# A two-layer graph network: the last aggregation takes in the layer normalization and sums its weights on VectorE; the first output projection gets x tile by tile on SyncE's queue

## What was changed

In `from_turned` with x (layer 0): x and the bias row no longer come in one load each on GpSimd's queue; SyncE's queue loads the bias and x's first tile after the first weights, and each other tile of x behind the pieces of its node tile. VectorE's sums for the next attention vectors (L502, fed by GpSimd's queue) start three tiles later. In `from_turned` without x: scores are spread a tile earlier, maxima are taken in tiles 4 to 6, and the rows u and v are made, stored and loaded back (`uv_next`) inside this block.

In `aggregate_last`: the rounding of h moves from GpSimd to ScalarE and VectorE; TensorE no longer multiplies every weight by a column of ones (10 of 55 products a step): VectorE adds the steps' weights (`add`) and TensorE sums them once per part. The rounded weights have room for ten steps. In the second part TensorE finishes the first three tiles together, then tile by tile; each group is normalized and stored as it ends. `normalize` isn't called there any more.

```diff
...
+        FIRST_SUMS = 3
+        SUMS_OVER = 2 * NT - FIRST_SUMS
...
+            if x is not None:
+                dma_in_two(sp, b_row[:], bias.rearrange("(o f) -> o f", o=1).broadcast_to([T, D]), bias_in)
+                dma_in_two(sp, out_rows[:, 0, :], rows_of(x)[:, 0, :], x_in[0])
...
             for half in range(2):
                 for t in range(1 - half, NT):
                     for kh in range(2):
                         load_f(half, t, kh)
-                    if extra and half and t == 4:
+                    if x is not None and half == 0:
+                        dma_in_two(sp, out_rows[:, t, :], rows_of(x)[:, t, :], x_in[t])
+                    if extra and half and t == 3:
...
+                for kind in range(2):
+                    dma_in_two(sp, uv_next[:, kind, :], core.uv_rows[kind, 0:NT, :].rearrange("(o t) p -> o (t p)", o=1)
+                               .broadcast_to([T, N]), uv_in)
+                sp.wait_ge(uv_in, 64)
...
                 pool.wait_ge(hi_done, PARTS - 2)
-                pool.dma_start(out_rows[:], rows_of(x)).then_inc(small_in, 16)
-                pool.dma_start(b_row[:], bias.rearrange("(o f) -> o f", o=1).broadcast_to([T, D])).then_inc(small_in, 16)
                 weighed.loads(pool, lambda n: w1[n // KD * 2:n // KD * 2 + 2, n % KD * 128:(n % KD + 1) * 128, :].rearrange("u p c -> p u c"),
...
-                        wait_apart(dve, small_in, 32)
+                        dve.wait_ge(bias_in, 32)
+                    if half == 0:
+                        dve.wait_ge(x_in[t], 32)
...
-                        for n in range(weighed.chunks * (half * NT + t) // (2 * NT), weighed.chunks * (half * NT + t + 1) // (2 * NT)):
+                        at = half * NT + t - FIRST_SUMS
+                        for n in range(weighed.chunks * max(at, 0) // SUMS_OVER, weighed.chunks * max(at + 1, 0) // SUMS_OVER):
...
-                    if extra and half and t == 3:
+                    if extra and half and t == 2:
                         keep_turned(0, turned)
-                    if extra and half and t >= NH:
-                        for n in range(2):
-                            maximum(2 * (t - NH) + n)
+                    if extra and half and 4 <= t < 7:
+                        for n in ((0, 1, 2), (3, 4, 5), (6, 7, 8, 9))[t - 4]:
+                            maximum(n)
+                    if extra and half and t == 7:
+                        spread_maxima()
+                    if extra and half and t == 8:
+                        keep_turned(1, turned_b)
...
+                    if extra and half and t == 7:
+                        pe.wait_ge(steps, 3)
+                        pe.wait_ge(turned_kept, 1)
+                        nc.tensor.transpose(p_s[0:2 * NT, 0:T], uv[:].rearrange("p a t -> p (a t)"), ident[0:T, 0:T]).then_inc(turned_done, 1)
...
+    TOGETHER = ORDER[:3]
     OPENS = (12, 14, 9, 10, 6, 3, 4, 0)
+    GROUPS = [tuple(range(NH)), (NH + 2, NH + 3, NH + 4), (NH + 1,), (NH,)]
+    TILES = [t for group in GROUPS for t in group]
+    room = core.G.rearrange("p t n -> p (t n)").bitcast(F32)
...
-        e = sb("e_l", [T, RING, 2, DH], F32)
-        p_hi = sb("p_hi_l", [T, RING, DH], F32R)
-        p_lo = sb("p_lo_l", [T, RING, DH], F32R)
+        p_hi = sb("p_hi_l", [T, NT, DH], F32R)
+        p_lo = sb("p_lo_l", [T, NT, DH], F32R)
+        e = room[:, 0:RING * 2 * DH].rearrange("p (r a n) -> p r a n", r=RING, a=2)
+        acc = room[:, RING * 2 * DH:(RING * 2 + 2) * DH].rearrange("p (a n) -> p a n", a=2)
...
-            for kind in range(2):
-                dma_in_two(sp, uv[:, kind, :], core.uv_rows[kind, 0:NT, :].rearrange("(o t) p -> o (t p)", o=1)
-                           .broadcast_to([T, N]), in_sem)
...
+            for n, t in enumerate(TILES):
+                sp.wait_ge(normed, n + 1)
+                if n >= SPLIT_FROM:
+                    sp.wait_ge(normed_low, n - SPLIT_FROM + 1)
+                dma_in_two(sp, rows_of(out)[:, t, :], y2[:, t, :], out_stored)
+            sp.wait_ge(out_stored, 32 * NT)
...
-            for s in range(NT):
-                pool.tensor_copy(h_hi[:, s, :], h2[:, s, :]).then_inc(h_hi_done, 1)
-                pool.wait_ge(h_hi_done, s + 1)
-                pool.tensor_tensor(h_lo[:, s, :], h2[:, s, :], h_hi[:, s, :].bitcast(F32), ALU.subtract).then_inc(h_split, 1)
...
+                if part == 0:
+                    a.activation(h_hi[:, s, :], h2[:, s, :], ACT.Copy).then_inc(h_hi_done, 1)
...
+            for q, group in enumerate(GROUPS):
+                ts = slice(group[0], group[-1] + 1)
+                act.wait_ge(var_done, q + 1)
+                a.activation(root[:, ts], var[:, ts], ACT.Sqrt).then_inc(root_done, 1)
+                act.wait_ge(ln_steps, 5 * (q + 1))
+                for t in group:
+                    low = 0 if n < SPLIT_FROM else D // 2
+                    a.activation(y2[:, t, low:], y2[:, t, low:], ACT.Identity, scale=better[:, t:t + 1],
+                                 bias=shift[:, t:t + 1]).then_inc(normed, 1)
+                    n += 1
...
+            def add(g):
+                part, s = divmod(g, NT)
+                if s == 0:
+                    return
+                before = e[:, (g - 1) % RING, 0, :] if s == 1 else acc[:, part, :]
+                if s > 1:
+                    dve.wait_ge(added, part * (NT - 1) + s - 1)
+                dve.wait_ge(p_ready, g + 1)
+                v.tensor_tensor(acc[:, part, :], before, e[:, g % RING, 0, :], ALU.add).then_inc(added, 1)
 
             def divisors(part):
-                dve.wait_ge(p_used, (part + 1) * NT)
+                dve.wait_ge(sums_ready, part + 1)
...
+            def leave(part, d):
+                for j in range(3):
+                    y_piece = y2[:, part * NH + d, j * PIECE:(j + 1) * PIECE]
+                    last = v.scalar_tensor_tensor(y_piece, piece(part, d, j)[0], sums[:, 1, d:d + 1], y_piece, ALU.mult, ALU.add)
+                last.then_inc(left, 1)
+
+            def normalization(q):
+
+                group = GROUPS[q]
+                ts = slice(group[0], group[-1] + 1)
+                dve.wait_ge(left, sum(len(g) for g in GROUPS[:q + 1]))
+                for t in group:
+                    for half in range(2):
+                        last = v.bn_stats(stats[:, t, half, :], y2[:, t, half * (D // 2):(half + 1) * (D // 2)])
+                last.then_inc(stats_done, 1)
...
+                v.tensor_scalar(var[:, ts], moments[:, ts, 1], EPS, None, ALU.add).then_inc(var_done, 1)
+                dve.wait_ge(root_done, q + 1)
+                v.reciprocal(inv[:, ts], root[:, ts]).then_inc(ln_steps, 1)
...
+                    if t in TILES[SPLIT_FROM:]:
+                        v.tensor_scalar(y2[:, t, 0:D // 2], y2[:, t, 0:D // 2], moments[:, t, 0:1], better[:, t:t + 1],
+                                        ALU.subtract, ALU.mult).then_inc(normed_low, 1)
...
             for g in range(STEPS):
                 part, s = divmod(g, NT)
                 if part == 0:
-                    pe.wait_ge(h_split, s + 1)
-                pe.wait_ge(p_split, g + 1)
+                    rest_of_h(s)
...
+                if g and s != 1:
+                    rest_of_p(g - 1)
+                add(g)
+                if s == 1:
+                    rest_of_p(g - 1)
+                if g == NT + 1:
+                    divisors(0)
+                    dve.wait_ge(base_done, NT)
+                    for d in ORDER:
+                        leave(0, d)
+            rest_of_p(STEPS - 1)
+            normalization(0)
+            divisors(1)
+            for k, d in enumerate(ORDER):
+                dve.wait_ge(tile_done, k + 1)
+                leave(1, d)
+                if k >= 2:
+                    normalization(k - 1)
...
+            def products(g, d):
+                part, s = divmod(g, NT)
+                for pp, moving in ((p_hi, (h_hi, h_lo)), (p_lo, (h_hi,))):
+                    stationary = pp[:, s, d * T:(d + 1) * T]
+                    for hp in moving:
+                        for j in range(3):
+                            to, opens = piece(part, d, j)
+                            last = nc.tensor.matmul(to, stationary, hp[:, s, j * PIECE:(j + 1) * PIECE],
+                                                    start=(s == 0 and opens and pp is p_hi and hp is h_hi),
+                                                    stop=(s == NT - 1 and pp is p_lo), skip_group_check=True)
+                return last
+
+            def sum_weights(part):
+                pe.wait_ge(added, (part + 1) * (NT - 1))
+                for d in range(NH):
+                    last = nc.tensor.matmul(p_o[:, 7, 256 + 2 * d:258 + 2 * d], acc[:, part, d * T:(d + 1) * T], ones[:],
+                                            start=False, stop=True, skip_group_check=True)
+                last.then_inc(sums_ready, 1)
...
+            for s in range(NT):
```

(185 more changed lines are left out.)

4 lines of the change are left out of this document (removed).

## What the kernel has to compute

```python
# layer 0: three attention convolutions (4 heads of 192) of x1, then the output projection
node_emb = concatenate([relu(gat_conv(x1, src, dst, W, a_s, a_d, b)) for ...], axis=1)   # 1250 x 2304
x = layernorm(x + relu(node_emb @ W_out + b_out))
# layer 1: attention with 4 heads of 512, elu, then attention with 1 head of 768
h = h @ W2                                              # 1250 x 2048 @ 2048 x 768
e = leaky_relu((h * a_src).sum(-1)[src] + (h * a_dst).sum(-1)[dst], 0.2)
p = exp(e - segment_max(e, dst)[dst])
out = segment_sum(p / (segment_sum(p, dst)[dst] + 1e-16) * h[src], dst) + b2
x = layernorm(x + out)                                  # (x - mean) / sqrt(var + 1e-5)
```

## Baseline

| what | value |
|---|---|
| time, median of 3 runs | 2172.72 us |
| the profiled execution: its time / its span | 2165.81 us / 2164.0 us |
| mean granted TensorE clock of the span | 0.941 of full speed |
| PE (TensorE matmul) busy | 1872.8 us (87%) |
| DVE (VectorE) busy | 1483.7 us (69%) |
| ACT (ScalarE) busy | 963.4 us (45%) |
| POOL (GpSimd) busy | 199.6 us (9%) |
| DMA | 237.73 MB, mean 110 GB/s |

### One profiled run, no edit

The page is one execution under the profiler, slowest core; times in us unless marked ns, Lnnn a source line. Parts: engine busy times, 40 slices in busy tenths (PEclk is TensorE's granted clock), DMA queues, the critical chain, the costliest instruction groups (busy, mean ns, idle before and its releaser), DMA issues. The chain is left out here.

```text
span 2164.0 us, 30233 instructions
## 1 busy us (share of the span) xinstructions
PE 1872.8 (87%) x11452; PEld 1785.0 (82%) x11452; DVE 1483.7 (69%) x2447; ACT 963.4 (45%) x1446; POOL 199.6 (9%) x161
## 2 busy tenths in 40 slices
PE   5999899967999999952999799969999968995993
PEld 4666699967999999952999599969999968995993
DVE  7887689978888889721565449348888863335842
ACT  1222221217779787830232322257888853333411
POOL 5010021200000000000000101100000000004500
PEclk9999999988999999976999899989999989998997
DMA  3121145344234333146655456473243217455002
GB/s 112 47 70 48 63 129 152 98 114 123 80 87 114 105 108 86 60 135 173 191 152 162 128 151 173 134 181 99 84 139 96 75 56 222 108 136 131 1 1 72
DMA packets 203526, 237.73 MB, mean 110 GB/s; under 512 B 99598, under 2 KB 178534, under 8 KB 203394
## 3 DMA queue, kind: packets, MB, share of 16 engines
q1 hardware_dynamic: 193314, 204.09, 33.5%
q0 software_dynamic: 9312, 29.14, 4.7%
q10 hardware_dynamic: 768, 2.70, 0.4%
HBM read 173.99 MB, written 61.90 MB: 109 GB/s over the span
## 5 line engine op out<-in xcount | busy, mean ns | idle before, releaser
L946 PE MATMUL p_o<-h_in,p 125*125 125x193 f32 x2400 | 405.7, 332 | 42.6 <-ACT res L843 21.7
L946 PEld LDWEIGHTS p_o<-h_in,p 125*125 125x125 f32 x2400 | 399.5, 191 | 45.9 <-issue 24.7
L1669 PE MATMUL p_y<-fw_hi,f_hi 128*125 128x384 f32 (+1 forms) x680 | 236.1, 347 | 88.3 <-DVE f_lo L1543 87.5
L866 ACT ACTIVATE e<-uv,col 125x1250 f32<-125x1250 f32 x240 | 298.5, 1359 | 17.3 <-DMA uv<-uv_rows 15.0
L1404 PE MATMUL p_o<-p_hi,h_parts 125*128 125x416 f32 (+1 forms) x960 | 282.6, 355 | 25.2 <-DVE p_lo L1338 19.0
L1669 PE MATMUL p_y<-fw_lo,f_hi 128*125 128x384 f32 (+1 forms) x680 | 233.7, 344 | 0.0
L1669 PE MATMUL p_y<-fw_hi,f_lo 128*125 128x384 f32 (+1 forms) x680 | 233.2, 343 | 0.0
L900 DVE TENSOR_TENSOR e<-e 125x1250 f32<-125x1250 f32 x120 | 174.1, 1451 | 67.6 <-ACT e L866 67.5
L1543 DVE TENSOR_TENSOR f_lo<-f_raw,f_hi 128x1125 fp32r<-128x1125 f32 (+1 forms) x80 | 101.1, 1265 | 169.4 <-ACT f_hi L1643 169.4
L1643 ACT ACTIVATE f_hi<-f_raw 128x1125 fp32r<-128x1125 f32 (+1 forms) x80 | 87.4, 1093 | 275.0 <-PE p_y L1669 221.0
L1404 PEld LDWEIGHTS p_o<-p_hi,h_parts 125*128 125x128 f32 x960 | 181.6, 189 | 31.2 <-issue 19.2
(11 more groups left out here) (220 smaller groups left out, 3330.7 us busy)
## 6 DMA issues: line engine op xcount, KB each, us to landing
f_raw<-turned SPq DMA_DIRECT2D x40, 562.5 KB
f_raw<-turned SPq DMA_DIRECT2D x40, 500.0 KB
h_rows<-h_out SPq DMA_DIRECT2D x32, 560.0 KB
h_parts<-h_rows SPq DMA_DIRECT2D x40, 448.0 KB
uv<-uv_rows SPq DMA_DIRECT2D x24, 546.9 KB
turned<-out_f SPq DMA_DIRECT2D x18, 625.0 KB
h_rows<-h_out SPq DMA_DIRECT2D x24, 424.4 KB
h_in<-h_rows SPq DMA_DIRECT2D x24, 424.4 KB
```

The costliest lines, as they stand in the source:

```text
L866: last = a.activation(e[:, g % RING, kind, :], uv[:, hh, kind, :], ACT.Exp, bias=col_src[kind][:, bass.ds(i * 2 + hh, 1), s])
L946: last = nc.tensor.matmul(p_o[:, b, n * 256:n * 256 + C0 + 1], p[:, g % RING, d * T:(d + 1) * T], h_in[:, hh, s, 0:C0 + 1], start=(s == 0 ...
L1669: last = nc.tensor.matmul(p_y[:, t % 2, 0:CW + extra], fp[:, kh, kk, :], wp[:, k, :], start=(k == 0 and n == 0), stop=(k == K - 1 and n == 2))
```

## On the chip

Run time went down by 3.3%.

The kernel after takes 2099.23 us (median of 4 runs, 2098.93 to 2102.01), beside 2172.33 us before in the same session: a ratio of 0.9672, 95% interval 0.9658 to 0.9685. Its profiled execution took 2099.49 us, with a span of 2097.7 us; the mean granted TensorE clock is 0.949 (before 0.941).

The account below looks back on a forecast made before the run. The prediction named no single bound: it went by stretch, saying the chain of waits tells little. Terms 32 + 12 + 21 + 23 - 16 gave 72 to 80 us, taken as 77: 2096 us, between 2076 and 2120.

Parts of the forecast that it names:

- First projection: First projection: VectorE's 38.2 us stall nearly goes, 6 us left for x and weights sharing the DMA; gain 32 us.
- VectorE stands in order behind its first attention sum: First projection: that sum's operand waits on GpSimd's queue behind all of x, 38.2 us idle; TensorE gets no low parts.
- sums three tiles later: First projection: together with x spread over the tiles, this should nearly remove the 38.2 us stall; joint gain 32 us.
- Start of the aggregation: Last aggregation's start: u and v loaded under the projection let ScalarE start at once; gain 12 us.
- Products by ones: Last aggregation's middle: 200 of 1100 products, 0.116 us each, fall away; gain 23 us, less 2 for sums that stay.
- Costs: Last aggregation: TensorE waiting about 9 us, change of parts about 4, lower clock about 3; 16 us lost.
- The waits for low parts: Last aggregation: VectorE, slowed beside GpSimd's ten bias additions and with little lead, makes TensorE wait about 9 us.
- The change of parts: Last aggregation: VectorE empties PSUM before making the next weights, about 4 us more than before.
- The lower clock: Last aggregation: lower clock after the waits costs about 3 us.
- End: After the last product: one tile left to leave, normalize and store, about 11 us remain of 34; gain 23 us.
- the middle of the aggregation: Last aggregation's products: gain 23 us without the weights' sums, less 2 for sums that stay; costs of 16 us counted separately.
- the 5 more: Whole kernel: terms gave 72 to 80 us by how the costs overlap; the prediction took 77.

## Afterwards

### Why the prediction was right, and where it was not

It forecast 2096 us, between 2076 and 2120; 2099.23 us were measured. It split the gain over two places, and that holds: with the first projection's edit undone alone the kernel takes 2120.18 us, so some 22 us come from there and the other 51 from the last aggregation.

The main causes of the measured 73 us, by size: after TensorE's last product 8.8 us remain of 34.2, because the tiles of the second part end one after the other and are normalized and stored as they end (with all five ending together 21.8 us remain and the kernel takes 2106.86 us); the first projection takes 217.4 us instead of 241.2; the aggregation's products take 123.0 us instead of 136.1; and TensorE is idle for 9.9 us before them instead of 22.2.

- First projection, forecast 32 us, measured 23.8. The step that failed: "VectorE stands in order behind its first attention sum", as the only cause of the stall, with sums three tiles later as part of the cure. It was right that the load of all of x made that sum's operand late, and that VectorE stood behind it. But beside the same load the next tile's second piece was rounded only 22.6 us after ScalarE was ready for it, and the bias row came behind x. With the sum three tiles later but x still in one load, the kernel took 2125.84 us, no better than with the sum in place (2120.18). Step by step, with the sums at tile 0: one load 242.4 us, the same load split into 112 and 13 rows 227.0 us, tile by tile 211.0 us. About half of the 31 us is thus the unsplit transfer, which kept only 0.31 to 0.32 of the DMA engines busy at about 127 GB/s and so held the sum's operand back until 50 us after TensorE's first product (split, 34 us). The other half went when x no longer came whole: until then the next tile's second piece was there only 36 to 37 us after that product, split or not. 31 us are nearly the forecast figure; but the later sums, which the prediction counted as part of the gain, cost 6.4 us, since two chunks around a change of their vector meet in one tile. Without that delay the kernel took 2091.37 us.
- Start of the aggregation, forecast 12 us, measured 12.3. No run isolates it; the trace shows ScalarE at work from the first microseconds of the block, and TensorE idle for 9.6 us where it had been for 21.8.
- Products by ones, forecast 23 us for 200 at 0.116 us. With 160 of them put back the kernel took 2111.90 us; they cost 16.7 us, 0.104 us each, of which 5.6 us vanish in waits that are there anyhow. 200 at 0.104 us are 21 us; the term was 2 us too large.
- Costs, forecast 16 us, too high. The waits for low parts beside the busy GpSimd were 4.2 us, not 9: VectorE had a larger lead than was counted, with the low parts of five steps made 3 us into the additions while TensorE was in its third. Without GpSimd's additions the first part is 6.4 us shorter (2095.60 us in all). The change of parts cost 3.5 us of waits against 3.4 before, where 4 more were forecast. The lower clock, put at 3 us, doesn't show there: the mean granted clock of the 20 us from the change on is 0.91, and was 0.83 before.
- End, forecast 23 us, measured 25.4, with the forecast chain: one tile to leave, normalize and store.

The two misses cancel by luck: 8 us too much gain in the first projection, and 8 us too little in the middle of the aggregation (5 us forecast, 13.1 measured), where the costs were put some 10 us too high and the products by ones 2 us. The terms add up to 72 us; the 5 more that the forecast of 2096 us takes, for costs that overlap, stand on no row. The total was better than its terms.

### What to carry to other kernels

Ask of a late operand both what stands ahead of it, on its own queue and on the others, and how much of the DMA its neighbours use: a busy share of 0.3 beside waiting engines was here a transfer of 125 rows, and splitting 125 rows into 112 and 13 was worth 15 us of the projection here before anything was reordered. Work that is spread over fewer tiles to be out of the way can make two dependent chunks meet; look at where the borders of its buffers fall. And let the last tiles finish one by one: it shortens the end by all but one tile's work, for a cost of 2.5 us in the products here.

### What was not expected of the hardware

- A load of 125 rows of x on GpSimd's queue kept 0.31 to 0.32 of the DMA engines busy at 126 to 128 GB/s (1000 to 1010 us, three kernels). From 980 to 1000 us the share was 0.70 with it, and 1.04 (as the profile counts it) with the same load split into 112 and 13 rows. What stood behind it on its own queue came 16 us sooner by the split (34 us after TensorE's first product, not 50). A piece on another queue came no sooner (36 and 37 us).
- A product of two columns costs 0.104 us, about as much as one of 256 columns (21.40 us for 180, 0.119 us).
